# Folding a low-rank correction into a weight: transposed on TensorE, or laid out turned and added on VectorE

### What does this kernel compute?

```python
def attn(x, Wqkv, bqkv, Wproj, bproj):            # 16 heads of 64, causal
    q, k, v = jnp.split(x @ Wqkv + bqkv, 3, axis=-1)
    ...
    out = softmax(where(causal, q @ k.T * scale, -inf)) @ v
    return out @ Wproj + bproj

def ffn(x, W, b, V_r, C):                         # W 1024x1024, V_r and C 1024x32
    base = jnp.einsum('bsd,od->bso', x, W) + b
    correction = jnp.einsum('bsr,or->bso', jnp.einsum('bsd,dr->bsr', x, V_r), C)
    return base + correction

x = x + attn(layernorm(x), ...)
x = x + ffn(layernorm(x), ...)
```

### What does the change do?

The host hands over the feed-forward weight and both factors transposed. The VRT and CT units go. GpSimd clears a 128-row area, and loads the two factors into its first 32 rows; the fold is then one 128-row matmul, whose other 96 rows are zero. The weight arrives in two halves of 512 columns, and VectorE adds the block to the product on the way out of PSUM. The scheduler's cost of a WE unit goes from 3.5 to 1.0.

```diff
     def unit(self, kind, *args):
-        if kind in ("XT", "HT", "AT", "VRT", "CT"):
+        if kind in ("XT", "HT", "AT"):
             self.items.append((2.1, ("U", (kind, *args), 0, True)))
             self.end_of[(kind, *args)] = len(self.items)
         elif kind == "WE":
-            self.items.append((3.5, ("U", (kind, *args), 0, True)))
+            self.items.append((1.0, ("U", (kind, *args), 0, True)))
...
         if tb == G - 1:
-            w.unit("VRT")
-            w.unit("CT")
+            w.side("LVC")
...
-        vr_st = E(nc.sbuf_tensor("vr_st", [128, KC, 32], BF16))
-        c_st = E(nc.sbuf_tensor("c_st", [128, KC, 32], BF16))
...
-        w_st = wq
+        w_st = wq.rearrange("p c n -> p (c n)").rearrange("p (h c n) -> p h c n", h=2, c=KC)
...
-        vrT = spare[0:32, 0:1024]
-        cT = spare[0:32, 1024:2048]
+        vrT = spare[:, 0:1024]
+        cT = spare[:, 1024:2048]
...
-            e.dma_start(out=vr_st[:], in_=vr_d.rearrange("(c p) n -> p c n", p=128)).then_inc(d_vc, DMA16)
-            e.dma_start(out=c_st[:], in_=cmat_d.rearrange("(c p) n -> p c n", p=128)).then_inc(d_vc, DMA16)
...
+                elif s[0] == "LVC":
+                    po.wait_ge(s_u, number["K", G - 2, NP - 1] + 1)
+                    e.memset(spare[:, 0:2048], 0.0).then_inc(s_zero, 1)
+                    po.wait_ge(s_zero, 1)
+                    e.dma_start(out=vrT[0:32, :], in_=vrT_d[:, :]).then_inc(d_vc, DMA16)
+                    e.dma_start(out=cT[0:32, :], in_=cmatT_d[:, :]).then_inc(d_vc, DMA16)
                 elif s[0] == "LWF":
                     po.wait_ge(s_u, number["Q", G - 1, NP - 1] + 1)
-                    e.dma_start(out=w_st[:], in_=wffn_d.rearrange("(r p) n -> p r n", p=128)).then_inc(d_wf, DMA16)
+                    for oh in range(2):
+                        e.dma_start(out=w_st[:, oh, :, :], in_=wffnT_d.rearrange("(r p) n -> p r n", p=128)[:, :, 512 * oh:512 * oh + 512]).then_inc(d_wf[oh], DMA16)
...
-                    elif kind in ("VRT", "CT"):
-                        src = vr_st if kind == "VRT" else c_st
-                        pe.wait_ge(d_vc, 2 * DMA16)
-                        for c in range(KC):
-                            i = e.transpose(bank_bf(n)[0:32, c * 128:(c + 1) * 128], src[:, c, :], id_b[:])
-                        i.then_inc(s_u, 1)
                     elif kind == "WE":
                         dc, oh = a
-                        pe.wait_ge(d_wf, DMA16)
-                        pe.wait_ge(*evacuated("CT"))
-                        e.matmul(bank(n), vrT[:, dc * 128:(dc + 1) * 128], cT[:, oh * 512:(oh + 1) * 512], start=True, stop=False)
-                        for j in range(4):
-                            i = e.matmul(bank(n)[:, j * 128:(j + 1) * 128], w_st[:, 4 * oh + j, dc * 128:(dc + 1) * 128], id_b[:],
-                                         start=False, stop=(j == 3))
-                        i.then_inc(s_u, 1)
+                        pe.wait_ge(s_zero, 1)
+                        pe.wait_ge(d_vc, 2 * DMA16)
+                        e.matmul(bank(n), vrT[:, dc * 128:(dc + 1) * 128], cT[:, oh * 512:(oh + 1) * 512],
+                                 start=True, stop=True).then_inc(s_u, 1)
...
-                    elif kind in ("VRT", "CT"):
-                        e.tensor_copy(vrT if kind == "VRT" else cT, bank_bf(n)[0:32, :]).then_inc(s_ue, 1)
                     elif kind == "WE":
                         dc, oh = a
-                        e.tensor_copy(weff[:, dc, oh * 512:(oh + 1) * 512], bank(n)).then_inc(s_ue, 1)
+                        dv.wait_ge(d_wf[oh], DMA16)
+                        e.tensor_tensor(weff[:, dc, oh * 512:(oh + 1) * 512], bank(n), w_st[:, oh, dc, :], ALU.add).then_inc(s_ue, 1)
...
-        "wffn": np.ascontiguousarray(np.asarray(W, dtype=np.float32)),
+        "wffnT": np.ascontiguousarray(np.asarray(W, dtype=np.float32).T),
...
-        "vr": np.ascontiguousarray(np.asarray(V_r, dtype=np.float32)),
-        "cmat": np.ascontiguousarray(np.asarray(C, dtype=np.float32)),
+        "vrT": np.ascontiguousarray(np.asarray(V_r, dtype=np.float32).T),
+        "cmatT": np.ascontiguousarray(np.asarray(C, dtype=np.float32).T),
```

More of the change, by code:

```diff
@@ L342, in build_nc @@
     bproj_d = nc.dram_tensor("bproj", [D], F32, kind="ExternalInput")
-    wffn_d = nc.dram_tensor("wffn", [D, D], F32, kind="ExternalInput")
+    wffnT_d = nc.dram_tensor("wffnT", [D, D], F32, kind="ExternalInput")
     bffn_d = nc.dram_tensor("bffn", [D], F32, kind="ExternalInput")
-    vr_d = nc.dram_tensor("vr", [D, 32], F32, kind="ExternalInput")
-    cmat_d = nc.dram_tensor("cmat", [D, 32], F32, kind="ExternalInput")
+    vrT_d = nc.dram_tensor("vrT", [32, D], F32, kind="ExternalInput")
+    cmatT_d = nc.dram_tensor("cmatT", [32, D], F32, kind="ExternalInput")
     identb_d = nc.dram_tensor("identb", [128, 128], BF16, kind="ExternalInput")
@@ L446, in build_nc @@
         d_vc = E(nc.semaphore("d_vc"))
-        d_wf = E(nc.semaphore("d_wf"))
+        d_wf = [E(nc.semaphore(f"d_wf{i}")) for i in range(2)]
         d_wp = [E(nc.semaphore(f"d_wp{i}")) for i in range(2)]
@@ L473, in build_nc @@
         s_x2b = E(nc.semaphore("s_x2b"))
+        s_zero = E(nc.semaphore("s_zero"))
         block = E(nc.Block())
```

### Where does the old version spend its time?

One profiled execution on the slowest core, in us unless ns is written; L12 is line 12 of the kernel. 1 busy time (PEld: TensorE's weight loads), 2 busy tenths in 40 slices (PEclk: granted clock), 3 DMA queues, 4 the chain that ended last, 5 costly groups with the idle time before them and its releaser, 6 DMA issues.

```text
span 524.4 us, 13243 instructions; the slowest of 8 cores (518.2 to 524.4 us)
## 1 busy us (share of the span) xinstructions
PE 482.6 (92%) x5089; PEld 274.3 (52%) x5089; DVE 247.8 (47%) x411; ACT 301.6 (58%) x382; POOL 169.9 (32%) x158
## 2 busy tenths in 40 slices
PE   0779999999999999999999999999999999999996
PEld 0444444555555555555555555655555555555542
DVE  4440245765655454442233445645444453545563
ACT  2363203556567576666565767776767677676512
POOL 1130013441321111111200755565345353535323
PEclk9979999999999999999999999999999999999999
DMA  7999910111110110400620455122222222210112
GB/s 182 225 147 181 155 50 1 41 42 43 42 41 1 42 42 1 121 1 2 114 49 2 68 115 96 47 84 81 82 81 83 81 82 81 82 41 3 72 51 120
DMA packets 19341, 37.77 MB, mean 72 GB/s; under 512 B 3641, under 2 KB 11857, under 8 KB 19281
## 3 DMA queue, kind: packets, MB, share of 16 engines
q1 hardware_dynamic: 7601, 26.31, 15.4%
q0 software_dynamic: 11680, 10.62, 14.5%
HBM read 39.15 MB, written 8.39 MB: 91 GB/s over the span
## 4 chain that ended last, share of the span: by engine, by line
PE 79%; DVE 7%; issue 5%; DMA 4%; ACT 2%; POOL 2%; DVEq 0%; ACTq 0%; SPq 0%; POOLq 0%
PE fb L616 43%; PE sc L704 13%; PE pv L725 12%; PE sc L616 6%; ACT p_sb L869 2%; DMA wv<-wqkv 2%; DVE stats L750 1%; POOL p_sb L588 1%; DVE stats L751 1%; PE fb L676 1%; DMA k_fm<-x 1%; DMA x_in<-x 1%; DVE qa L797 1%; PE fb L662 1%; PE fb L683 1%
## 5 line engine op out<-in xcount | busy, mean ns | idle before, releaser
L869 ACT ACTIVATE p_sb<-sc 128x1024 bf16<-128x1024 f32 (+1 forms) x288 | 265.6, 975 | 163.0 <-PE sc L704 162.2
L588 POOL TENSOR_TENSOR p_sb<-p_sb,tri_sb 128x512 bf16<-128x512 bf16 x64 | 72.9, 1160 | 226.2 <-ACT p_sb L869 226.2
L725 PEld LDWEIGHTS pv<-v_sb,p_sb 128*128 128x128 bf16 x2176 | 86.7, 98 | 28.3 <-issue 4.0
L616 PE MATMUL fb<-wv,xnt 128*128 128x512 bf16 x392 | 95.9, 381 | 2.9 <-DVE wq L808 0.8
L725 PE MATMUL pv<-v_sb,p_sb 128*128 128x65 bf16 x2176 | 93.2, 193 | 1.8 <-POOL p_sb L588 1.7
L704 PE MATMUL sc<-qa,k_fm 64*128 64x256 bf16 (+1 forms) x1152 | 88.5, 266 | 3.4 <-ACT p_sb L869 2.0
L608 POOL TENSOR_TENSOR wq<-wq,bfn_bc 128x512 f32<-128x512 f32 x32 | 39.9, 1267 | 78.1 <-DVE xn_b L767 66.7
L616 PE MATMUL fb<-xnt,wk 128*128 128x512 bf16 x248 | 60.6, 380 | 2.1 <-DVE k_fm L797 1.1
L616 PE MATMUL fb<-xnt,wq 128*128 128x512 bf16 x248 | 60.2, 380 | 1.4 <-DVE k_fm L797 0.8
L616 PEld LDWEIGHTS fb<-wv,xnt 128*128 128x128 bf16 x392 | 34.4, 98 | 45.5 <-issue 11.4
L616 PE MATMUL fb<-wk,qa 128*128 128x512 bf16 x224 | 54.7, 380 | 0.9 <-DVE wq L808 0.9
(11 more groups left out here) (80 smaller groups left out, 353.1 us busy)
## 6 DMA issues: line engine op xcount, KB each, us to landing
x_in<-x SPq DMA_DIRECT2D x22, 512.0 KB, 3.9
y<-wq SPq DMA_DIRECT2D x16, 512.0 KB, 2.7
xnt<-x SPq DMA_DIRECT2D x6, 512.0 KB, 3.8
k_fm<-x SPq DMA_DIRECT2D x4, 512.0 KB, 7.6
wq<-wqkv POOLq DMA_DIRECT2D x2, 1024.0 KB, 23.8
wk<-wqkv POOLq DMA_DIRECT2D x2, 1024.0 KB, 28.7
wq<-wffn POOLq DMA_DIRECT2D x1, 2048.0 KB, 15.7
wk<-wproj POOLq DMA_DIRECT2D x16, 128.0 KB, 3.8
```

What stands on the lines that cost most here:

```text
L588: e.tensor_tensor(part, part, tri01[:].unsqueeze(1).broadcast_to((128, 4, 128)), ALU.mult).then_inc(s_mask, 1)
L616: i = e.matmul(bank(n), lhsT(kc), rhs(kc), start=(kc == 0), stop=(kc == KC - 1))
L725: i = e.matmul(pv[:, qt, 66 * h:66 * h + 65], p_sb[:, n % P_BUFS, 2 * (h % 2) + h // 2, 128 * qt:128 * qt + 128], v_sb[:, ki, 4 * q + h, 0 ...
L869: e.activation(p_sb[:, n % P_BUFS, :, off:256], sc[:, n % 2, :, :].rearrange("p b (h c) -> p (b h) c", h=2)[:, :, off:256], AF.Exp, bias=0 ...
```

### How long did it take before?

| what | value |
|---|---|
| time, median of 3 runs | 525.67 us (525.55 to 526.21) |
| span of the profiled execution, slowest core | 524.4 us (cores: 518.2 to 524.4 us) |
| busy: PE, DVE, ACT, POOL | 482.6, 247.8, 301.6, 169.9 us |
| chain that ended last | PE 79%, DVE 7%, issue 5%, DMA 4%, ACT 2%, POOL 2% |
| L660 PE 32-row matmul, 512 columns, x16 | 6.2 us busy, 385 ns each |
| L662 PE transpose of the weight, 128 columns, x64 | 6.3 us busy, 222 ns each |
| L654 PE transposes of the factors, x16 | 1.2 us busy |
| L802 DVE cast of a fold block, x16 | 10.6 us busy, 688 ns each |
| L799 DVE copy of a turned factor, x2 | 1.3 us busy |
| weight `wq<-wffn`, one request of 2048 KB at 251.1 us | 15.7 us to landing |
| POOL mask pair (L588 x2) at 229.0 and 242.7 us | 2.27 and 2.26 us |
| first and last fold matmul (L660) | 292.1 and 331.2 us |

### What was expected?

The prediction took TensorE to bound the kernel where the change acts: 525.7 - 7.6 (folds, factors) + 0.5 (GpSimd) + 3.2 (bank waits) = 521.8 us, or 521.0 with half those waits; forecast 521.3 us, range 518.2 to 524.8.

### Did it help?

The edit cost 1.6% of the run time.

The change makes the kernel slower: 534.41 us (533.26 to 535.24, 4 runs) against 525.61 us before in the same session, ratio 1.0163 (95% interval 1.0144 to 1.0182), +8.8 us.

What follows compares the result with a forecast made beforehand.

Steps and rivals of the forecast that it cites:

- TensorE is busy for 49.95 of 50 us, so what is taken off it comes off the end: In the window with all sixteen folds, TensorE time removed shortens the kernel, unless it turns into a wait.
- 6.1 us forecast for the folds: On TensorE, each of eight fold pairs shrinks from 1.20 to 0.44 us, 0.76 us less: a gain of 6.1 us.
- The two turned factors, 1.5 us: Their units go from TensorE; 1.55 us pass from first transpose to next chain, 0.48 us of it waiting for their copy.
- VectorE's cast becomes an addition at the same price, and the feed-forward weight lands in time: VectorE's 0.69 us cast becomes a same-shape addition; weight requested some 40 us before the first fold, no stall expected.
- GpSimd's memset and requests, 0.5 us for a collision: Near 230 us GpSimd gets a memset and two small requests among its mask pairs; 0.5 us allowed as a loss.
- One wait of about 0.6 us for a bank per pair of folds, two thirds of which come, 3.2 us: Short folds no longer cover VectorE's 0.69 us bank emptying; all waits would take 4.8 us, 3.2 us is given back.
- a way to a slower kernel: Second fold and chain behind each wait 0.65 us per pair, 10.4 us in all: 528.5 us; slower by over 0.2%, chance 0.07.
- a gain of 7.6 us: Gross gain on TensorE from the shorter fold pairs and the removed factor units, before collision and bank waits.

### Why was the prediction wrong?

Forecast were 521.3 us, a gain of 4.4 us; measured was a loss of 8.8 us. The main cause is the order of the steps, which two costs in the scheduler changed for the whole kernel: that of a fold (one of the sixteen steps that make the effective weight, 3.5 to 1.0) and that of preparing the two factors (4.2 to nothing). With the change's operations and the old order the kernel takes 524.79 us (ratio 0.9972 to the kernel before); with the old operations and the change's order 537.43 us (1.0213); with both changed 534.41 us (1.0163).

- TensorE is busy for 49.95 of 50 us, so what is taken off it comes off the end: wrong, and it would have been wrong without the new order too. In the old order a fold pair shrank from 1.20 to 0.44 us as forecast, and the stretch from the pair to the next chain (the eight matmuls of a projection unit) stayed at 2.42 and 2.41 us, because two exponentials of 1.02 us per attention batch set its length; the scores waited 0.52 us for ScalarE instead. TensorE's busy share hid a balance of two engines, batch by batch: where a whole chain fills the gap between two batches TensorE sets the length, where a fold pair does, ScalarE. Of 6.1 us forecast for the folds, 0.4 us came (40.53 us against 40.94 us from the first fold to the transposes behind the last). The Trainium skill's Perfetto Trace Analysis, under Identifying the Most-Contended Engine, warns that matmul busy time is no good measure of how near a kernel is to roofline, since pipelined matmuls look smaller in a trace. Here that busy time misled in another way: TensorE was busy for 49.95 us in 50 us, and 0.76 us per pair could be taken out of it with next to no gain.
- The two turned factors, 1.5 us: right. Between the masks on either side of them 1.5 us were gained with the old order.
- VectorE's cast becomes an addition at the same price, and the feed-forward weight lands in time: right, 0.69 us before and 0.68 us after, and no engine waited for that weight.
- GpSimd's memset and requests, 0.5 us for a collision: no cost was seen; they ran from 224.88 to 228.34 us, between mask pairs at 222.68 and 237.58 us.
- One wait of about 0.6 us for a bank per pair of folds, two thirds of which come, 3.2 us: the mechanism was right, the size was not. Each fold fills one of two PSUM banks, which VectorE must empty before the unit after next may write there. In the trace after, the folds hold TensorE for 12.2 us instead of 3.5 us, 8.7 us of waits; before the change they held it for 9.5 us. A pair beside a chain takes 1.39 us instead of 0.44 us, since one wait is not 0.6 us but nearly 1 us: VectorE's 0.69 to 0.75 us plus the ways to it and back. Nor did attention steps take a third of the waits away: there were eight. One of them was 1.81 us, as VectorE had layer norm statistics in its queue ahead of the fold's addition. Two kernels test this, both with the change and with the weight of the projection requested early. With VectorE's additions cut to an eighth of their columns, all else equal, that kernel gained 0.62% (3.3 us, with what a lower clock behind one of the waits had cost); with folds kept out of gaps with chains it gained 0.83% (4.4 us).
- Missing from the sum altogether: the projection's weight. The new order brings the first projection chain to 309.6 us while the last requests for its weight leave GpSimd at 306.36 us, behind a mask that waits for exponentials. The chain waited 3.04 us, and after it TensorE was granted 0.50 of its clock from 312 to 316 us and 0.69 in the 4 us after that, which cost another 2.7 us on that core. With all eight requests at one earlier place the kernel took 531.83 us (1.0109), 2.8 us less by the ratios.
- Also missing: the clock. The drop to 1.2 GHz came behind a stretch with 1.30 us of work in 4 us, and in the kernel with the early requests behind a wait of 1.82 us (a chain took 3.37 us instead of 1.90). It is not the main cause: after the change core 1 kept the full clock through the folds (mean 0.997) and took 528.8 us, where core 1 before had taken 522.8 us (mean 0.996). The Trainium skill's TensorE: Matmul & The Clock Gate, under Why this matters for your kernels, says to avoid long idle gaps of TensorE between matmul bursts, as its throughput drops after them. By that rule a long wait costs more than its own length; the trace agrees, with 2.7 us behind a wait of 3.04 us, and shows the same behind shorter ones, one of them of 1.12 us (core 5 after the change, where the chain behind it took 3.54 us).
- The prediction also named a way to a slower kernel: two waits of 0.65 us in every pair, 10.4 us in all, and 528.5 us. It had the right sign and nearly the right waits at the folds (8.7 us measured). But it set them against a gain of 7.6 us that ScalarE does not let come, left out weight and clock, and dropped the 0.5 us for GpSimd that the main sum has.

By ratios, the order's 1.9% splits into 0.54% for the late weight, 0.83% for folds beside chains, and 0.54% that stays open. The steps are differences of kernels that differ in more than one place of the order, so the split is good to some tenths of a per cent. The 0.83% may be too small: the kernel with folds kept out of gaps with chains has a wait of its own, 1.70 us at a fold behind an attention transposition, which the change has not. In the trace of the slowest core after the change, the folds are 2.7 us longer than before, the wait for the weight is 3.0 us and the low clock behind it 2.7 us; less the 1.5 us of the turned factors that makes 6.9 us of the 9.2 us by which the span grew. What the other 2.3 us are is not shown; the attention running further ahead of the other units is a candidate that no run settles.

### What carries over to other kernels?

A cost constant in a scheduler is part of the kernel: when an operation gets shorter, first keep its old cost, so that the order stays, and measure the operation alone; then change the order and look for units that stand directly beside each other on a ring of two banks. A busy share near 100% does not say that an engine sets the time: measure the distance between two fixed points of the batch, and ask what the next engine needs at least for it. And whatever moves work forward in time also moves the need for its data; requests that stand in order with other work of their engine do not move along.

### What did the runs show of the hardware that was not expected?

- A 128-row fold, padded with zeros, was no longer in its sequence than a 32-row one: the 32-row fold held TensorE for 0.32 us until the first transpose behind it (303.83 to 304.15), two 128-row folds took 0.44 us together until the products behind them (306.28 to 306.72), 0.22 us each. What follows the fold differs, so it is not shown that the padding made the difference.
- What a wait of one to two microseconds costs differs between cores with the same program. After the change, the chain behind the wait for VectorE of 1.81 to 1.82 us took 1.89 us on five cores and 3.34 to 3.54 us on three; the first projection chain took 3.54 us behind a wait of 1.12 us on core 5 and 1.89 us behind 1.55 us on core 1. The mean clocks of the cores were 0.990 to 0.997, their spans 526.1 to 533.6 us.
